# Projection stage with the convolution's result computed turned, and float32r queries and keys in attention, in a three-stage kernel on one Trainium2 core

## What was changed

In the projection, theta and phi are kept as float32r stacks (high and low part) and scored in two products for each tile in place of three of bf16; y is computed turned (64 channels on the partitions, two halves of the keys side by side), so that its scaling, its turning and its accumulation onto x go: the scaling is folded into one DVE operation that adds the turned x, which PE turns by itself from a copy that POOL shifted by the folded bias. The second part of the values' products moves behind the output's. LayerNorm's scaling goes from DVE to ACT. Queries and keys are cut into two float32r parts in place of three of bf16, the second directly from PSUM by one DVE operation. In attention, the stacks have three pairs of float32r parts (48 rows a head); even and odd heads lie at partitions 0 and 64, and fills alternate between them. Masking takes two products of 64 rows for each fill, issued after the exponential's scores. The maxima go back for each four heads, in place of each eight. `prepare_weights` builds the constants for it (64-row pieces of the identity and of the mask, doubled output weights). The core of the diff:

```diff
-QK_TERMS = [(0, 0), (0, 1), (1, 0), (1, 1), (0, 2), (2, 0)]
+QK_TERMS = [(0, 0), (1, 0), (0, 1)]
 SCORE_ROWS = len(QK_TERMS) * DK
+SIDE = 64
...
-    heads = slice(half * HEADS // 2, (half + 1) * HEADS // 2)
...
+    pairs = slice(half * HEADS // 4, (half + 1) * HEADS // 4)
+    for x in range(2):
+        for n, terms in enumerate(QK_TERMS):
+            for o, (part, dst) in enumerate(zip(terms, (q, k))):
+                row = x * SIDE + n * DK
+                sp.dma_start(dst[row:row + DK, pairs, :].bitcast(F32), qk_v[b, o, half, part][:, x::2, :])\
+                    .then_inc(loaded, 16)
...
-            def scores(b):
...
+            def scores(b, slot):
+                pe.wait_ge(s.thetaphi_read, 2 * b + 2)
+                if past(b, 1):
+                    pe.wait_ge(s.x1_ready, NB * b)
                 for t in range(NB):
-                    for i, (a, c) in enumerate(((0, 0), (0, 1), (1, 2))):
...
+                    pe.matmul(conv_ps[:, t, :], th[slot][:, t * P:(t + 1) * P], ph[slot][:, :], start=True, stop=False)
+                    pe.matmul(conv_ps[:, t, :], th[slot][0:CI, t * P:(t + 1) * P], ph_low[slot][:, :],
+                              start=False, stop=True).then_inc(s.s_done, 1)
...
-            def output(b, xb, gb, g_read):
-                pe.wait_ge(s.g_ready, g_read)
+            def attended(b, gb):
+                pe.wait_ge(s.g_ready, b + 1)
                 pe.wait_ge(s.pt_read_act, 2 * b + 2)
                 pe.wait_ge(s.pt_read_dve, 2 * b + 2)
-                for t in range(NB):
...
+                for i in range(2):
+                    for half in range(2):
+                        j = 2 * half + i
+                        mm = pe.matmul(conv_ps[half * CI:(half + 1) * CI, 2, :], gb[:, j, :], probT[:, j, :],
+                                       start=(i == 0), stop=(i == 1))
                 mm.then_inc(s.y_done, 1)
+                pe.wait_ge(s.shifted, b + 1)
                 for t in range(NB):
                     for k in range(KC):
-                        mm = pe.matmul(z_ps[:, t, k * P:(k + 1) * P], xb[:, k, t * P:(t + 1) * P], keep.ident[:, :],
...
+                        mm = pe.transpose(xT_ps[:, t, k * P:(k + 1) * P], xsh[:, k, t * P:(t + 1) * P], keep.ident[:, :])
+                    if t % 2:
+                        mm.then_inc(s.xT_done, 1)
+            def output(b):
                 pe.wait_ge(s.yT_ready, b + 1)
                 for t in range(NB):
-                    mm = pe.matmul(z_ps[:, t, :], yT[:, t * P:(t + 1) * P], keep.wzT[:, :], start=False, stop=(t % 2 == 1))
+                    mm = pe.matmul(z_ps[t], yT[:, t * P:(t + 1) * P], keep.wzT[:, :], start=True, stop=True)
                     if t % 2:
                         mm.then_inc(s.z_done, 1)
             def step(b, slot, loads, more):
                 if more:
                     theta_phi_g(b + 1, (slot + 1) % XS, loads + (slot + 1) // XS)
-                scores(b)
-                if past(b, 1):
-                    norm_transposed(b - 1, 2 * b + 3 if more else 2 * B)
+                scores(b, slot)
+                if past(b, 1):
+                    norm_transposed(b - 1, 2 * b + 4 if more else 2 * B)
                 probs_transposed(b)
                 if past(b, 1):
                     queries_keys(b - 1)
-                    values(b - 1)
-                output(b, xs[slot], g[slot], b + 2 if more else B)
+                attended(b, g[slot])
+                if past(b, 1):
+                    values(b - 1, 0)
+                output(b)
+                if past(b, 1):
+                    values(b - 1, 1)
...
-            def theta_phi(b):
...
+            def theta_phi(b, slot):
+                for i, (bias, to) in enumerate(((keep.theta_b, th[slot]), (keep.phi_b, ph[slot]))):
                     act.wait_ge(s.thetaphi_done, 2 * b + i + 1)
-                    nc.scalar.activation(tp[:, i, :], side_ps[:, THETA_PHI_BANKS[i], :], ACT.Identity, bias=bias[:, 0:1])\
-                        .then_inc(s.thetaphi_read, 1)
+                    nc.scalar.activation(to[:, :], side_ps[:, THETA_PHI_BANKS[i], :], ACT.Identity, bias=bias[:, 0:1])\
+                        .then_inc(s.thetaphi_high, 1)
+            def normalise(b):
+                act.wait_ge(s.rstd_ready, b + 1)
+                if past(b, 1):
+                    act.wait_ge(s.uT_done, KC * b)
+                for t in range(NB):
+                    last = nc.scalar.activation(u[:, t, :], x1[:, t, :], ACT.Identity, bias=nshift[:, t:t + 1],
+                                                scale=rstd[:, t:t + 1])
+                last.then_inc(s.u_ready, 1)
...
-                    nc.scalar.activation(qk[:, i, :], side_ps[:, bank, :], ACT.Identity, bias=keep.qk_b[:, i:i + 1])\
-                        .then_inc(s.qk_read, 1)
+                    nc.scalar.activation(parts[:, i, 0, :], side_ps[:, bank, :], ACT.Identity,
+                                         bias=keep.qk_b[:, i:i + 1]).then_inc(s.qk_high, 1)
...
             def output(b):
-                act.wait_ge(s.yT_done, b + 1)
...
+                act.wait_ge(s.y_done, b + 1)
+                nc.scalar.copy(yT[:, :], conv_ps[:, 2, :]).then_inc(s.yT_ready, 1)
+                if past(b, 1):
+                    act.wait_ge(s.x1_ready, NB * b)
                 for i in range(2):
-                    act.wait_ge(s.z_done, 2 * b + i + 1)
-                    nc.scalar.copy(x1[:, 2 * i:2 * i + 2, :], z_ps[:, 2 * i:2 * i + 2, :]).then_inc(s.x1_ready, 1)
+                    act.wait_ge(s.xT_done, 2 * b + i + 1)
+                    nc.scalar.copy(xT[:, 2 * i:2 * i + 2, :], xT_ps[:, 2 * i:2 * i + 2, :]).then_inc(s.xT_read, 1)
...
-        def cut(eng, link, i, done):
...
-            def split(b):
...
+            def theta_phi(b, slot):
+                dve.wait_ge(s.thetaphi_high, 2 * b + 1)
+                nc.vector.scalar_tensor_tensor(th[slot][CI:P, :], side_ps[CI:P, THETA_PHI_BANKS[0], :],
+                                               keep.theta_b[CI:P, 0:1], th[slot][CI:P, :].bitcast(F32),
+                                               ALU.add, ALU.subtract).then_inc(s.thetaphi_read, 1)
+                dve.wait_ge(s.thetaphi_high, 2 * b + 2)
+                nc.vector.scalar_tensor_tensor(ph_low[slot][:, :], side_ps[0:CI, THETA_PHI_BANKS[1], :],
+                                               keep.phi_b[0:CI, 0:1], ph[slot][0:CI, :].bitcast(F32),
+                                               ALU.add, ALU.subtract).then_inc(s.thetaphi_read, 1)
+            def statistics(b):
+                link = chain(dve, s.mv_step, 2, b, keep.passed)
+                dve.wait_ge(s.x1_ready, NB * (b + 1))
                 for t in range(NB):
-                    if t % 2 == 0:
-                        dve.wait_ge(s.x1_ready, 2 * b + t // 2 + 1)
                     last = nc.vector.bn_stats(stats[:, t, :], x1[:, t, :])
                 link(last)
                 for t in range(NB):
                     last = nc.vector.bn_aggr(mv[:, t, :], stats[:, t, :])
-                last.then_inc(s.mv_ready, 1)
...
+            def queries_keys(b):
+                for i, bank in enumerate(QK_BANKS):
+                    dve.wait_ge(s.qk_high, 4 * b + i + 1)
+                    nc.vector.scalar_tensor_tensor(parts[:, i, 1, :], side_ps[:, bank, :], keep.qk_b[:, i:i + 1],
+                                                   parts[:, i, 0, :].bitcast(F32), ALU.add, ALU.subtract)\
+                        .then_inc(s.qk_read, 1)
...
+            def inverse_sums(b):
+                dve.wait_ge(s.exp_done, NB * b + NB)
+                nc.vector.reciprocal(rsum[:, :], sums[:, :]).then_inc(s.rsum_ready, 1)
             def output(b):
-                dve.wait_ge(s.exp_done, NB * b + NB)
...
+                dve.wait_ge(s.rsum_ready, b + 1)
+                if past(b, 1):
+                    dve.wait_ge(s.u_ready, b)
+                    dve.wait_ge(s.x1b_ready, b)
+                for t in range(NB):
+                    dve.wait_ge(s.xT_read, 2 * b + t // 2 + 1)
+                    dve.wait_ge(s.z_done, 2 * b + t // 2 + 1)
+                    nc.vector.scalar_tensor_tensor(x1[:, t, :], z_ps[t], rsum[:, t:t + 1], xT[:, t, :],
+                                                   ALU.mult, ALU.add).then_inc(s.x1_ready, 1)
...
+            def shift(b, slot, loads):
+                wait_apart(pool, x_loaded[slot], 16 * loads, keep.passed)
+                if past(b, 1):
+                    wait_apart(pool, s.xT_done, 2 * b, keep.passed)
+                for k in range(KC):
+                    last = nc.gpsimd.tensor_scalar(xsh[:, k, :], xs[slot][:, k, :], keep.z_shift[:, k:k + 1], None, ALU.add)
+                last.then_inc(s.shifted, 1)
...
-            def keys(b):
...
+    def of_quad(j, f):
+        g = FILLS * (j % 2) + f
+        return g % 2, g // 2
...
-            def load_max(unit, slot, half):
-                sp.wait_ge(s.mrow_ready, unit + 1)
```

(116 more changed lines are left out.)

295 lines of the change are left out of this document (119 added, 176 removed).

## The program it belongs to

```python
# x: (B=16, C=256, N=512)
theta = theta_w @ x + theta_b; phi = phi_w @ x + phi_b; g = g_w @ x + g_b       # 64 channels each
attn = softmax(theta^T @ phi, axis=-1)                                         # (B, 512, 512)
y = attn @ g^T
z = (w_w @ y^T + w_b - bn_mean) * bn_gamma / sqrt(bn_var + 1e-5) + bn_beta
x1 = z + x                                                                     # tokens t = x1^T
qkv = layernorm(t) @ w_qkv + b_qkv                                             # 16 heads, dk = 16
t = t + softmax(causal(q k^T / 4)) @ v @ w_out + b_out
t = t + experts(layernorm(t))                                                  # not touched
```

## The kernel as it stood

| | |
|---|---|
| median of three runs | 2399.61 us |
| the profiled execution's own time | 2401.73 us |
| its span | 2400.0 us |
| PE busy | 2065.4 us, 86% |
| PE weight loads (PEld) busy | 1499.9 us, 62% |
| DVE busy | 1450.6 us, 60% |
| ACT busy | 952.9 us, 40% |
| POOL busy | 791.3 us, 33% |
| DMA | 221.76 MB, mean 92 GB/s; 167190 of 198303 packets under 2 KB |
| projection, to about 638 us | PE busy 484.6 of the 576 us from 30 to 606, granted clock 0.88 |
| attention, 638 to 1505 us | PE busy 760.0 of 867 us, granted clock 0.89, DMA share 0.65 |
| experts, from 1505 us | PE busy 795.2 of 895 us, granted clock 0.94 |

### Its profile

One profiled execution on the slowest core, in us unless ns is written; L12 is line 12 of the kernel. 1 busy time (PEld: TensorE's weight loads), 2 busy tenths in 40 slices (PEclk: granted clock), 3 DMA queues, 4 the chain that ended last, 5 costly groups with the idle time before them and its releaser, 6 DMA issues. The chain is left out here.

```text
span 2400.0 us, 40930 instructions
## 1 busy us (share of the span) xinstructions
PE 2065.4 (86%) x13847; PEld 1499.9 (62%) x13863; DVE 1450.6 (60%) x3033; ACT 952.9 (40%) x1634; POOL 791.3 (33%) x1122
## 2 busy tenths in 40 slices
PE   5889889888588989889888888539999999999996
PEld 3667667666344444444444444329898988899985
DVE  4677678777566666666666665465554555555543
ACT  1323323323054444454544545225444453535440
POOL 1233233233332222223222223123445444444432
PEclk9889889888689888899989998769999999999997
DMA  1232332336377676766677773122323332433347
GB/s 49 79 105 80 122 111 73 122 109 110 114 102 118 101 113 102 104 97 97 97 120 112 107 116 59 44 97 36 79 63 68 76 69 56 86 58 66 47 113 219
DMA packets 198303, 221.76 MB, mean 92 GB/s; under 512 B 27405, under 2 KB 167190, under 8 KB 198167
## 3 DMA queue, kind: packets, MB, share of 16 engines
q1 hardware_dynamic: 172244, 185.57, 36.6%
q0 software_dynamic: 24576, 33.57, 8.6%
q10 hardware_dynamic: 1348, 0.93, 0.1%
HBM read 127.20 MB, written 92.27 MB: 91 GB/s over the span
## 5 line engine op out<-in xcount | busy, mean ns | idle before, releaser
L1030 DVE TENSOR_REDUCE pmax<-s_ps 128x4 f32<-128x512 f32 x640 | 422.2, 685 | 276.1 <-PE s_ps L875 266.3
L1012 ACT ACTIVATE prob<-s_ps 128x512 f32<-128x512 f32 x640 | 368.7, 600 | 450.7 <-PE s_ps L891 448.9
L1171 POOL TENSOR_SCALAR_AFFINE_SELECT prob<-prob 128x256 f32<-128x256 f32 (+1 forms) x640 | 232.2, 365 | 607.4 <-ACT prob L1012 601.6
L872 PE MATMUL s_ps<-k_stack,q_stack 96*128 96x256 bf16 (+3 forms) x1024 | 296.1, 328 | 94.3 <-DMA k_stack<-qk_dram 55.8
L1407 PE MATMUL out_ps<-w_part,h_part 128*128 128x256 f32 x3072 | 366.6, 280 | 10.1 <-DVE out_part L1552 10.1
L1391 PE MATMUL h_ps<-exT_part,w_part 128*128 128x512 f32 x1536 | 363.0, 396 | 10.1 <-DVE exT_part L1507 7.0
L1407 PEld LDWEIGHTS out_ps<-w_part,h_part 128*128 128x128 f32 x3072 | 359.1, 190 | 11.5 <-DVE out_part L1552 11.5
L1351 POOL DMA_INDIRECT acc<-out,rows x128 | 205.9, 1608 | 417.8 <-DVE out L1555 300.0
L1391 PEld LDWEIGHTS h_ps<-exT_part,w_part 128*128 128x128 f32 x1536 | 288.8, 190 | 73.3 <-DVE exT_part L1507 7.6
L1452 ACT ACTIVATE h_raw<-h_ps,b 128x512 f32<-128x512 f32 x256 | 176.4, 689 | 311.4 <-PE h_ps L1391 189.6
L1531 DVE TENSOR_TENSOR h_part<-h_raw,h_part 128x512 fp32r<-128x512 f32 x256 | 177.3, 693 | 199.6 <-ACT h_part L1452 199.6
(11 more groups left out here) (194 smaller groups left out, 2730.1 us busy)
## 6 DMA issues: line engine op xcount, KB each, us to landing
qk_dram<-qk_parts SPq DMA_DIRECT2D x16, 1536.0 KB, 6.1
q_stack<-qk_dram SPq DMA_DIRECT2D x192, 128.0 KB, 7.8
k_stack<-qk_dram SPq DMA_DIRECT2D x192, 128.0 KB, 8.4
v_dram<-v_out SPq DMA_DIRECT2D x16, 1024.0 KB, 8.3
v<-v_dram SPq DMA_DIRECT2D x16, 1024.0 KB, 12.6
w_raw<-in_W SPq DMA_DIRECT2D x16, 1024.0 KB, 5.8
x_in<-in_x SPq DMA_DIRECT2D x16, 512.0 KB, 9.0
acc<-x1b SPq DMA_DIRECT2D x16, 512.0 KB, 2.9
```

Source lines behind the costliest of these rows:

```text
L872: pe.matmul(s1_ps[:, (j * FILLS + f) % 2, col:col + (t + 1) * P], qst[slot][0:SCORE_ROWS, h, t * P:(t + 1) * P], kst[slot][0:SCORE_ROWS, h ...
L1012: nc.scalar.activation(prob[:, j % SLOTS, f, :], s2_ps[:, (j * FILLS + f) % 2, :], ACT.Exp, scale=DK ** -0.5).then_inc(s.e_done, 1)
L1030: nc.vector.tensor_reduce(pmax[:, j % UNIT, f * NB:(f + 1) * NB], s1_ps[:, (j * FILLS + f) % 2, :].rearrange("p (k n) -> p k n", n=P), AX. ...
L1171: nc.gpsimd.affine_select(out=block, in_=block, compare_op=ALU.is_ge, fill=0.0, base=0, pattern=[[0, len(cols)], [1, P]][2 - len(block.sha ...
```

## On the chip

New time over old: 0.9474, so faster.

The kernel after takes 2273.32 us (median of 4 runs, 2264.55 to 2276.45), against 2398.65 us for the kernel before beside it: ratio 0.9474, 95% interval 0.9452 to 0.9497. The profiled execution's span is 2268.2 us.

What follows compares the result with a forecast made beforehand. The prediction took PE's order of work to set the projection's pace. From 2399.6 us it took 145 us off for the projection and added 23 us for attention, giving about 2278 us, range 2205 to 2350 us.

Steps and rivals of the forecast that it cites:

- The wait and the turning of y go, 4.9 us: Projection step: the new order removes the wait for scaled y with its turning and its copy's wait, 4.9 us.
- 2.9 us come back from the clock: Projection, behind the removed wait: PE at fuller clock gives back 1.7 us on the output and 1.2 us on theta.
- y turned gives 1.8 us: Projection step: computing y turned should take about half of 3.68 us, -1.8 us.
- Fewer score products and the cheaper turning of x give 1.8 us: Projection step: four fewer score products at the queries' rate, plus cheaper turning of x, about -1.8 us.
- LayerNorm's scaling on ScalarE costs 1 to 3 us of the gain: Projection: exponentials stand behind LayerNorm's scaling on ACT, giving 1 to 3 us back before the probabilities are turned.
- VectorE doesn't set the pace: Projection: DVE loses some ten operations a step, but PE's order of work sets the pace; no gain counted.
- The step is the same for each image, times 16: Projection: one step recurs every 35.14 us for each image; 9 us net, times 16, gives -145 us.
- In attention 45 us of waits on stack loads go: Attention: same bytes in packets twice as long; of PE's 55.8 us of waits, 45 us should go.
- Masking, weight loads and short products cost 68 us: Attention: +33 us for masking products with more columns, +35 us for weight loads and short 128-column products.
- A slower kernel through dearer short float32r products: Attention's scores 10 us an image dearer, projection gaining only 7 us an image: about 2448 us; slower given chance 0.05.

## Afterwards

### Why the prediction was right, and where it was off

The prediction said 2278 us and the kernel takes 2273.32 us. That the sum came so close is luck, as two misses cancel: the projection gained 171 us where 145 had been set down, and attention lost 41 us where 23 had been.

**The main cause of the faster kernel is the wait on TensorE's own path in the projection, and the clock behind it.** Between the output y and its product with the output weights, TensorE stood idle for 4.3 us of each step before, and the output product behind that wait ran at a granted clock of 0.50; after, the wait is gone and the clock there is 1.00. One step, from start to start of the groups of products, before and after:

| us | before | after |
|---|---|---|
| x turned, wait for the scaled y, y turned, wait for its copy | 6.91 | 0.85 |
| output product | 3.57 | 1.54 |
| theta and phi | 4.65 | 3.44 |
| y | 3.52 | 1.87 |
| convolution's scores | 2.38 | 3.40 |
| LayerNorm's result turned, with its wait | 1.82 | 1.67 |
| g, probabilities turned, queries, keys, values | 12.29 | 12.44 |
| sum | 35.14 | 25.21 |

With one wait of 4.39 us put back at that point in the kernel after, and nothing else changed but the order of the values' products, the kernel went to 2385.79 us, near the 2398 us of before: the step grew by 7.8 us, of which 3.0 us were the unchanged output and theta products at a lower clock (0.50 over the output product). That VectorE has no bf16 cuts of queries and keys to make any more is not the cause: with the cuts put back where VectorE was idle, and the attention of before, the step stayed at 25.2 us.

Step by step:

- *The wait and the turning of y go, 4.9 us.* It measured 6.91 - 0.85 = 6.06 us, of which 1.16 us is the cheaper turning of x: 4.90 us. Right.
- *2.9 us come back from the clock.* The output gained 2.03 us and theta with phi 1.21 us, 3.24 us together; the granted clock from 100 to 440 us rose from 0.87 to 0.99. Right, and shown by the wait put back, which brought output and theta to 3.57 and 2.66 us again.
- *y turned gives 1.8 us.* 1.65 us. Right.
- *Fewer score products and the cheaper turning of x give 1.8 us.* This term was mis-sized. x gave 1.16 us, but the eight float32r score products take 3.40 us where twelve of bf16 took 2.38 us. I had priced them as the queries' products, which are 0.24 us apart; they are 0.43 us apart, as each weight load of 0.18 to 0.19 us stands open ahead of 0.24 us of its product. They alternate between 128 and 64 rows, which may be why. With score products of 48 rows set between masking products of 128 in the kernel before, a 128-column product's distance to the next grew from 0.11 to 0.22 us, which is the same sign. The Trainium skill, "TensorEngine Tiling (Array Packing)", Key Properties, says that a change of the tiling mode drains the engine; the 0.22 us of the bf16 products agree. For the float32r scores the alternation is not shown to be the cause: the plain float32 products of theta and phi, with 128 rows throughout, have records 0.43 us apart too, with their loads open in the same way. That the low part with 128 rows would be cheaper here was not tried.
- *LayerNorm's scaling on ScalarE costs 1 to 3 us of the gain.* It did not. The wait ahead of the turned probabilities went from 0.78 to 0.57 us. The chain output, statistics, scaling and exponentials just fits behind PE's work. That it only just fits is shown by VectorE's eight cutting operations (4.6 us) put ahead of the statistics: the step was 30.8 us, and with them moved to where VectorE was idle it was 25.2 us and the first attention product came 80 us earlier. So "VectorE doesn't set the pace" holds for its amount of work and not for its order.
- *The step is the same for each image, times 16.* A misreading: before, steps of 35.1 and 36.6 us alternate, 35.9 us in the mean, and the one read was the short one. After, all take 25.2 us. From the first queries' product to the last, 15 steps on (the last is shorter, without a next image), 153.0 us went; with the fill of the loop (12.7 us earlier to the first) and the tail (5.4 us) it comes to 171 us.
- *In attention 45 us of waits on stack loads go.* 48.6 us went, and with the maxima's rows another 22 us. The reason given, packets twice as long, is not enough: with VectorE's reductions of the maxima shortened, the same loads in the same packets were waited for 54.8 us. That they were hidden because TensorE was held elsewhere is the likely reading, not one that a run shows by itself.
- *Nothing was set down for waits on the maxima that VectorE reduces.* They rose from 17.6 to 69.5 us, so that the stage's waits fell by 20 us in all (99 to 79 us) and not by 45. This term is what the forecast of attention missed in size.
- *Masking, weight loads and short products cost 68 us.* The number is near and the mechanism is not: the clock stood nowhere in attention's sum. The granted clock of the stage went from 0.90 to 0.76. Taking the waits off, PE's part of the stage was 779 us before and 841 us after, 61 us more; multiplied by the clock that is 701 and 639 us at full speed. By this estimate the new products, run in pairs on opposite halves of the rows, are less work than the old ones, and the lower clock turns that into 61 us more.
- *A slower kernel through dearer short float32r products* did not come: attention lost 2.6 us an image and not 10, and the projection gained 10.7 us an image and not 7. In attention a 128-column score product is 260 ns long in the records on average, one of 512 columns 586 ns, so the short one has its discount.

What lowered attention's clock: hardly the waits for VectorE, since 161 us less of its work, which halved them, moved the clock from 0.76 to 0.78 only. Not the four-byte type alone, since bf16 products of 48 and 50 rows in the kernel before took its attention from 878.7 to 1368 us at a clock of 0.58. All on one half of the rows, the new products ran at 0.57 with PE without a gap. What these have in common is few rows in use at a time: 96 and 98 rows gave 0.90, pairs of 48 and 50 on opposite halves 0.76, 48 and 50 alone 0.57 and 0.58. That is an argument from four kernels and not an isolated cause. Two things speak for care: a pair uses 98 rows while both of its products run, and yet the clock was 0.76; and with 48 and 50 rows weight loads stand open that were covered before, which the records' busy share doesn't show. The Trainium skill, "TensorE: Matmul & The Clock Gate", What's actually happening, says that the clock is set by how busy the engine has recently been. The busy share in the records is no measure of that here: at 99% busy the granted clock was 0.57. How much the open weight loads between products of 48 and 128 rows add in the bf16 run, and why pairs stay below 0.90, stays open.

The half of the change in attention does not pay. The new projection with the bf16 attention of before, and the bf16 cuts placed where VectorE was idle, takes 2251.86 us, ratio 0.939 against 0.9474 for the whole change.

### What to carry to other kernels

Find the point of a loop where TensorE waits on a chain of small steps and fill it with products that don't depend on it, or fold the chain away; here a wait of 4.4 us cost 7.8 us, so price the products behind a wait at the clock that they will get. A product with few rows is not a lighter product: halving the contraction of the score products made the attention stage half as long again (878.7 to 1368.1 us), so pack small contractions side by side on opposite halves of the rows or keep the rows full, and look at the distance from start to start where products of 128 rows alternate with ones of about 48. When a wait vanishes, ask whether its cause went or whether the engine that waited became slower.

### What the runs showed of the hardware that was not expected

- The granted clock of attention in four kernels with different rows (that the rows alone set it is not isolated): 0.90 with bf16 score products of 96 and 98 rows, 0.58 with the same products of 48 and 50 rows, PE 98% busy; 0.76 with float32r ones of 48 and 50 rows in pairs on opposite halves, 0.57 on one half, with PE 99% busy.
- Products on opposite halves of the rows start together. With all of them on one half, attention took 1336.8 us against 919.6 us; by time without waits times the clock, 119 us of that, at full speed, is work that no longer overlaps, and the rest goes with the clock (0.57 against 0.76).
- Neighbouring products with 48 and with 128 rows are 0.22 us apart at the lower clock where 96 and 128 are 0.11 us apart (bf16, 128 columns each). Float32r products that alternate between 64 and 128 rows are 0.43 us apart at full clock where the queries' and keys', with 128 rows throughout, are 0.24 us apart, at 512 columns each; whether the alternation does it is open.
